# The last attention stage cut into two tiles, the first placed beside the latent attention

**Trace summary.** One profiled execution on the slowest core, in us unless ns is written; L12 is line 12 of the kernel. 1 busy time (PEld: TensorE's weight loads), 2 busy tenths in 40 slices (PEclk: granted clock), 3 DMA queues, 4 the chain that ended last, 5 costly groups with the idle time before them and its releaser, 6 DMA issues.

```text
span 460.1 us, 8339 instructions
## 1 busy us (share of the span) xinstructions
PE 416.4 (90%) x3405; PEld 316.8 (69%) x3405; DVE 242.1 (53%) x482; ACT 212.3 (46%) x481; POOL 86.2 (19%) x79
## 2 busy tenths in 40 slices
PE   8799999999998988899889899999998997887997
PEld 4577787787876564454567778887996875455666
DVE  5566665565545386322356553364275525576571
ACT  2356565484554362112125654463566632344561
POOL 2140120300000302000042924018004440040000
PEclk9899999999999999999999999999999998998999
DMA  7602009100002797114492200201600021000000
GB/s 222 216 1 93 2 2 404 77 0 1 1 4 93 289 430 303 43 29 167 137 393 116 94 0 1 91 1 43 234 1 1 1 110 74 0 2 1 1 1 24
DMA packets 6682, 42.63 MB, mean 93 GB/s; under 512 B 817, under 2 KB 1457, under 8 KB 3826
## 3 DMA queue, kind: packets, MB, share of 16 engines
q1 hardware_dynamic: 6642, 42.06, 24.2%
HBM read 41.80 MB, written 0.26 MB: 91 GB/s over the span
## 4 chain that ended last, share of the span: by engine, by line
PE 69%; DVE 20%; ACT 6%; issue 3%; POOL 1%; DMA 1%; DVEq 0%; ACTq 0%
PE ps L505 60%; PE ps L641 3%; DVE work L1693 3%; PE ps L947 2%; DVE nmax L1935 2%; DVE ctxN L1700 1%; PE ps L1171 1%; DVE arena L2069 1%; ACT wide L1361 1%; ACT work L1444 1%; DVE keyS L1645 1%; DVE probT L1693 1%; DVE probT_low L1645 1%; DVE stats L1629 1%; ACT probT_high L1258 1%
## 5 line engine op out<-in xcount | busy, mean ns | idle before, releaser
L440 POOL TENSOR_TENSOR ctxT_parts<-wide,ctxT_parts 128x512 fp32r<-128x512 f32 x24 | 32.1, 1375 | 99.5 <-DVE ctxT_parts L1650 99.5
L1693 DVE CUSTOM_DVE_ANT_0 work<-ps,fside 128x1024 f32<-128x1024 f32 x24 | 29.2, 1221 | 38.9 <-PE ps L505 38.9
L1258 ACT ACTIVATE ctxN<-ps 128x512 f32<-128x512 f32 (+1 forms) x37 | 22.2, 599 | 50.1 <-PE ps L641 42.4
L505 PE MATMUL ps<-ctxT_parts,qp_high 128*128 128x512 f32 x128 | 38.2, 401 | 0.0
L1935 DVE TENSOR_REDUCE nmax<-ps 128x1 f32<-128x1024 f32 x16 | 19.5, 1219 | 31.7 <-PE ps L505 31.7
L505 PE MATMUL ps<-cst 128*128 128x512 bf16 (+1 forms) x126 | 34.4, 406 | 0.0
L505 PE MATMUL ps<-probT_high,natural 128*128 128x256 f32 x256 | 33.1, 286 | 0.9 <-ACT probT_high L1258 0.9
L505 PEld LDWEIGHTS ps<-probT_high,natural 128*128 128x128 f32 x256 | 31.2, 191 | 3.8 <-issue 3.8
L1258 ACT ACTIVATE arena<-ps 128x512 f32<-128x512 f32 (+2 forms) x31 | 17.9, 576 | 28.9 <-PE ps L505 28.9
L1295 ACT ACTIVATE work<-work,nmax 128x1024 f32<-128x1024 f32 x24 | 27.6, 1151 | 2.9 <-DVE nmax L1693 2.7
L505 PE MATMUL ps<-ctxT_parts,wkv_high 128*128 128x512 f32 x64 | 21.6, 419 | 7.2 <-DVE keyS L1645 4.8
(11 more groups left out here) (250 smaller groups left out, 878.7 us busy)
## 6 DMA issues: line engine op xcount, KB each, us to landing
ring<-in_experts SPq DMA_DIRECT2D x3, 2176.0 KB, 10.8
wide<-in_experts SPq DMA_DIRECT2D x3, 2176.0 KB, 17.1
wide<-in_ctxT SPq DMA_DIRECT2D x6, 1024.0 KB, 5.2
arena<-in_experts SPq DMA_DIRECT2D x2, 2176.0 KB, 10.0
ring<-in_ctxN SPq DMA_DIRECT2D x3, 1024.0 KB, 9.1
wide<-in_ctxT SPq DMA_DIRECT2D x4, 512.0 KB, 6.2
wide<-in_w_f SPq DMA_DIRECT2D x1, 2048.0 KB, 9.3
ring<-in_w_f SPq DMA_DIRECT2D x1, 2048.0 KB, 7.4
```

Source lines behind the costliest of these rows:

```text
L440: ins = nc.gpsimd.tensor_tensor(ctxT_parts[:, b % 2, 0, c, at], ctxT[:, b % 2, 0, c, at], ctxT_parts[:, b % 2, 1, c, at].bitcast(F32), ALU ...
L505: return nc.tensor.matmul(out, lhsT, rhs, start=start, stop=stop, **kw)
L1258: return nc.scalar.activation(out, in_, ACT.Copy, **kw)
L1693: nc.vector.tensor_tensor_reduce(out=work_a[u % 4], in0=banks(2 * (u % 2), 2), in1=fside[:], scale=-1.0, scalar=BIG, op0=ALU.add, op1=ALU. ...
```

**Timings so far.**

| | us |
|---|---|
| median of 3 runs (457.1 to 463.18) | 462.63 |
| the profiled execution's own time | 461.89 |
| its span in the trace | 460.1 |
| TensorE busy (matmul) | 416.4 (90%) |
| VectorE busy | 242.1 (53%) |
| ScalarE busy | 212.3 (46%) |
| GpSimd busy | 86.2 (19%) |
| chain that ended last, by engine | PE 69%, DVE 20%, ACT 6%, issue 3% |

**Reference program.**

```python
x = x + _L0_xattn_ref(...)   # and two more layers before these
x = x + _L1_xattn_ref(_layernorm(x), ctx_1024, ...)   # stage 3 (c): 8 heads of 64, 1024 keys
x = x + _L1_attn_ref(_layernorm(x), ...)              # stage 4 (e): 16 heads, keys through a latent of 64
x = x + _L1_ffn_ref(_layernorm(x), ...)               # stage 5 (f): the two branches below, summed

# stage 4 (e)
latent_kv = (k + v) @ W_down_kv
k_rec, v_rec = latent_kv @ W_up_k, latent_kv @ W_up_v
attn = softmax(clip(clip(q k_rec^T * scale) * decay));  out = (attn @ v_rec) @ Wo

# stage 5 (f), dense branch: 8 heads of 64
Q, K, V = jnp.split(jnp.einsum('bth,hnd->bntd', X, wqkv), 3, axis=-1)
Q, K = _rope(Q, pos, 32, 10000.0), _rope(K, pos, 32, 10000.0)
att = softmax(where(causal, Q K^T / sqrt(64), -inf));   out = (att @ V) @ wo
# stage 5 (f), routed branch: the same with its own weights, on the 8 rows of each
# head with the highest router score, each row's output times sigmoid(score)
```

**Modification.** Stage f is written as functions of a tile. Tile 0 gets PSUM banks 0 to 3 and tile 1 banks 4 to 7; the latent attention's tile 1 moves to banks 4 to 7, and some SBUF places move with it. The router product and the first two projection groups of tile 0 are issued between the terms of the last pair's values in c, the other steps of tile 0 between those of tile 1 of e, and tile 0's output product after the norm of tile 1 of f. The values' weights of f are loaded and split earlier, by a transfer of their own; the query and key weights' high parts are copied one pair earlier. The rotation is done in halves of 16 heads. `WIDE` of stages 4 and 5 becomes empty: the unit that took one exponential over 512 columns, with a subtraction and a sum on VectorE, takes eight of 64 columns on ScalarE like the others. The fillers of this part go from 66 matmuls to 24. The diff is cut to its core.

```diff
-Y_BANK = {(0, 0): 0, (0, 1): 1, (1, 0): 0, (1, 1): 1, (2, 0): 6, (2, 1): 7, (3, 0): 7, (3, 1): 1, (4, 0): 7, (4, 1): 1, (5, 0): 4, (5, 1): 5}
-LN_BANK = {(0, 0): 6, (0, 1): 7, (1, 0): 6, (1, 1): 7, (2, 0): 6, (2, 1): 7, (3, 0): 2, (3, 1): 3, (4, 0): 7, (4, 1): 3, (5, 0): 7, (5, 1): 6}
+Y_BANK = {(0, 0): 0, (0, 1): 1, (1, 0): 0, (1, 1): 1, (2, 0): 6, (2, 1): 7, (3, 0): 7, (3, 1): 4, (4, 0): 7, (4, 1): 6, (5, 0): 0, (5, 1): 4}
+LN_BANK = {(0, 0): 6, (0, 1): 7, (1, 0): 6, (1, 1): 7, (2, 0): 6, (2, 1): 7, (3, 0): 2, (3, 1): 3, (4, 0): 7, (4, 1): 5, (5, 0): 7, (5, 1): 7}
 Y_ORDER = ((0, 0), (0, 1), (1, 0), (1, 1), (2, 0), (2, 1), (3, 0), (4, 0), (3, 1), (4, 1), (5, 0), (5, 1))
 LN_ORDER = ((0, 0), (0, 1), (1, 0), (1, 1), (2, 0), (2, 1), (3, 0), (3, 1), (4, 0), (5, 0), (4, 1), (5, 1))
 Y_AT = {key: n + 1 for n, key in enumerate(Y_ORDER)}
 LN_AT = {key: n + 1 for n, key in enumerate(LN_ORDER)}
-KQ_BANK, V_BANK, SC_BANK, PT_BANK, PV_BANK = (7, 2), (7, 3), ((7, 7), (4, 5)), ((7, 7), (0, 2)), ((7, 7), (6, 7))
-WIDE = {1: (1, 3), 4: (3,), 5: (3,)}
+KQ_BANK, V_BANK, SC_BANK, PT_BANK, PV_BANK = (7, 6), (7, 7), ((7, 7), (4, 5)), ((7, 7), (6, 7)), ((7, 7), (4, 5))
+F_BANK = (0, 4)
+WIDE = {1: (1, 3), 4: (), 5: ()}
...
-        flat_e = w_c[:, 0:8 * P]
+        flat_e = w_c[:, 2 * KC * INNER:2 * KC * INNER + 8 * P]
...
-        uT = arena[:, 5120:5120 + KC * 2 * P].rearrange("p (c r) -> p c r", c=KC)
+        uT = w_c[:, 0:KC * 2 * P].rearrange("p (c r) -> p c r", c=KC)
...
+            sp.wait_ge(n_low, 4)
+            sp.dma_start(ring[:, WF_QK + WF_O:WF_QK + WF_O + WF_V], d["w_f"][:, WF_QK:WF_QK + WF_V]).then_inc(wv_in, 16)
             sp.wait_ge(c_u, PAIRS_C)
-            sp.dma_start(ring[:, WF_QK:WF_QK + WF_V + WF_O], d["w_f"][:, WF_QK:]).then_inc(wf_in, 16)
+            sp.dma_start(ring[:, WF_QK:WF_QK + WF_O], d["w_f"][:, WF_QK + WF_V:]).then_inc(wf_in, 16)
...
-            rstd_of(4, [1])
-            rstd_of(5, [1])
-            pool.wait_ge(wvf_high, 1)
             for c in range(KC):
+                pool.wait_ge(wvf_high, c + 1)
                 for h in range(2):
                     at = slice(h * INNER, (h + 1) * INNER)
                     ins = nc.gpsimd.tensor_tensor(wvf_parts[1][:, c, at], wv_f[:, c, at], wvf_parts[0][:, c, at].bitcast(F32), ALU.subtract)
             ins.then_inc(wvf_low, 1)
+            rstd_of(4, [1])
+            rstd_of(5, [1])
...
+            def f_project(t, g):
+
+                if g == 0:
+                    pe.wait_ge(xn_low, TT + t + 1)
+                    pe.wait_ge(wqk_low, KC)
+                if (t, g) == (1, 3):
+                    pe.wait_ge(f_rtr, 2)
+                mm_split(bank(F_BANK[t] + g), lambda a, c: xnT_parts[:, a, c, t * P:(t + 1) * P],
+                         lambda a, c: wqk_parts[a][:, c, g * INNER:(g + 1) * INNER], KC).then_inc(f_qk, 1)
+
...
+            def f_transposes(t):
+
+                pe.wait_ge(f_rot, 2 * t + 2)
+                pe.wait_ge(f_growr, t + 1)
+                src = qk_f[:, t].rearrange("p g h -> p (g h)")
+                for g in range(16):
+                    last = nc.tensor.transpose(bank(F_BANK[t] + g // 4)[:, g % 4 * P:(g % 4 + 1) * P], src[:, g * P:(g + 1) * P], ident)
+                    if g % 4 == 3:
+                        last.then_inc(f_qkT, 1)
+
+            def f_values(t, g):
+
+                pe.wait_ge(wvf_low, 1)
+                pe.wait_ge(f_qkTr, 4 * t + 3 + g)
+                mm_split(bank(F_BANK[t] + 2 + g), lambda a, c: xnT_parts[:, a, c, t * P:(t + 1) * P],
+                         lambda a, c: wvf_parts[a][:, c, g * INNER:(g + 1) * INNER], KC).then_inc(f_v, 1)
+
+            def f_scores(t):
+
+                pe.wait_ge(f_qkTr, 4 * (t + 1))
+
+                mm(bank(F_BANK[t] + 1), const("headparity")[0:E, :], negp[:, t].rearrange("p r k -> p (r k)"), True, False)
+                for flip in range(2):
+                    for r in range(PAIR8):
+                        for u in range(2):
+                            for e in range(2):
+                                kind = e ^ flip
+                                b = 2 * t + u
+                                at = (r * 2 + u) * S
+                                last = mm(bank(F_BANK[t] + kind)[e * S:(e + 1) * S, at:at + S],
+                                          qkT_f[e * D64:(e + 1) * D64, 8 * kind + r, b * S:(b + 1) * S],
+                                          qkT_f[e * D64:(e + 1) * D64, 8 * kind + 4 + r, b * S:(b + 1) * S],
+                                          kind == 0, kind == 0 or (r == PAIR8 - 1 and u == 1))
+                last.then_inc(f_sc, 1)
+
...
+                if last_pair:
+                    f_route(0)
+                    f_project(0, 0)
+                    f_project(0, 1)
                 if i == 6:
                     e_values(0, 0)
                 c_values(i, 2)
@@ -1124,130 +1228,47 @@
             for r in range(PAIR8):
                 if r == 2:
                     c_out(PAIRS_C - 1)
+                    f_gates(0)
                 pe.wait_ge(c_oT, PAIRS_C - 1 + r // 2)
                 last = mm(dst, oT[:, r, P:2 * P], wo_c[:, r, :], False, r == PAIR8 - 1)
             last.then_inc(y_ready, 1)
-            keep_clock(6, 4)
+            f_project(0, 2)
             norm_transposes(4, [1])
-            keep_clock(2, 4)
+            f_project(0, 3)
             e_queries_keys(1)
+            f_transposes(0)
             e_scores(1, 0)
             e_scores(1, 1)
+            f_values(0, 0)
             e_values_in(1)
-            keep_clock(30, 6)
+            f_values(0, 1)
+            f_scores(0)
+            keep_clock(4, 6)
             e_transposes(1, 0)
             e_transposes(1, 1)
-            pe.wait_ge(xnT_ready, LN_AT[5, 0])
+            f_prob_transposes(0)
             e_values(1, 0)
             e_values(1, 1)
-            keep_clock(2, 3)
+            f_prob_transposes(1)
             e_out(1)
-
-
-            keep_clock(6, 5)
+            f_outputs(0)
+            keep_clock(4, 7)
             norm_transposes(5, [1])
...
+            f_route(1)
+            f_out(0)
+            for g in range(4):
+                f_project(1, g)
+            f_gates(1)
+            keep_clock(4, 2)
             f_transposes(1)
-            f_values(0)
+            f_values(1, 0)
+            f_values(1, 1)
             f_scores(1)
-            f_values(1)
...
+            keep_clock(12, 2)
+            f_prob_transposes(2)
+            f_prob_transposes(3)
+            f_outputs(1)
+            f_out(1)
...
+                        for n in range(4):
+                            wqk_high_part(n)
                 else:
                     c_probT(2 * i)
                     c_o_out(i - 1)
                     c_probT(2 * i + 1)
-                    norm_copy(5, [0])
-                    wqk_high_part(2)
-                    wqk_high_part(3)
+                    act.wait_ge(wv_in, 32)
+                    copy(wvf_parts[0][:, 0], wv_f[:, 0]).then_inc(wvf_high, 1)
+                    f_norm_copy(0)
+                    copy(wvf_parts[0][:, 1], wv_f[:, 1]).then_inc(wvf_high, 1)
+                    f_sigmoid(0)
                 c_uT_out(i)
                 if i == 4:
                     e_values_out(0)
             c_o_out(PAIRS_C - 1)
 
 
+            f_project_out(0, 0)
+            f_project_out(0, 1)
+            f_project_out(0, 2)
             norm_copy(4, [1])
+            f_project_out(0, 3)
             e_queries_keys(1)
+            for g in range(4):
+                f_transposes_out(0, g)
             e_exp(1, 0)
+            f_values_out(0, 0)
             e_values_out(1)
             e_exp(1, 1)
+            f_values_out(0, 1)
+            f_exp(0)
+            f_exp(1)
             e_transposes_out(1)
...
+            f_probs_out(0)
+            f_outputs_out(0)
+            f_norm_copy(1)
+            f_sigmoid(1)
+            for g in range(4):
+                f_project_out(1, g)
+            for g in range(4):
+                f_transposes_out(1, g)
+            f_values_out(1, 0)
+            f_values_out(1, 1)
+            f_exp(2)
+            f_exp(3)
+            f_probs_out(1)
+            f_outputs_out(1)
...
+            def f_rotate(t, h):
+
+                dve.wait_ge(f_qkr, 4 * t + 2 * h + 2)
+                at = slice(16 * h, 16 * h + 16)
+                x1, x2 = qk_f[:, t, at, 0:16], qk_f[:, t, at, 16:32]
+                c_b, s_b = (v.unsqueeze(1).broadcast_to([P, 16, 16]) for v in (cos, sin))
+                if t:
+                    dve.wait_ge(f_rot, 2 * t + h)
+                nc.vector.tensor_tensor(rot[:, 0, at, :], x1, c_b, ALU.mult)
+                nc.vector.tensor_tensor(rot[:, 1, at, :], x2, s_b, ALU.mult)
+                nc.vector.tensor_tensor(rot[:, 2, at, :], x1, s_b, ALU.mult)
+                link(nc.vector.tensor_tensor(rot[:, 3, at, :], x2, c_b, ALU.mult))
+                nc.vector.tensor_tensor(x1, rot[:, 0, at, :], rot[:, 1, at, :], ALU.subtract)
```

(190 more changed lines are left out.)

96 lines of the change are left out of this document (14 added, 82 removed).

**Effect.** The edit cost 1.7% of the run time.

The kernel takes longer: 468.69 us in the median of 10 runs (467.23 to 473.55), against 463.44 us (457.1 to 464.18) of the kernel before. The ratio is 1.017, with a 95% interval of 1.012 to 1.022, some 8 us; the two medians lie 5.3 us apart. So the size of the loss is known to a few us only, its sign is clear. The likeliest time was said to be 455.5 us and the range ended at 464.

A forecast was written before the change was run, and what follows sets the result against it. The chain through TensorE, VectorE and ScalarE was taken to bound the last 82 us. The last stage's 16.8 us less, minus 7.3 for the latent chain and 3.8 for groups and routing, led to 455.5 us, range 446 to 464.

The forecast's parts named there:

- the work ahead of it: Before the last stage: the latent attention 7.3 us longer, projection groups and routing among the cross attention's values 3.8 us more.
- The last stage for one tile: After the latent output product: tile 1 alone was estimated at 40.7 us against 57.5 for both tiles, 16.8 less.
- the fillers' 15.9 us of busy time: In the last 82 us: TensorE looks busy, but 15.9 us of it are fillers.
- half of 5.6 us: Last stage, tile 1 alone: its transposes were estimated at 2.8 us, half of 5.6.
- The same sum: Last stage, tile 1 alone: the terms from norm to residual and store, adding up to 40.7 us.
- Copy and rotation: Last stage, tile 1 alone: the step between the four projection groups and the transposes, 2.6 us.
- Masks, exponentials and normalisings: Last stage, tile 1 alone: two of each, between scores and probability transposes, 5.6 us.
- The latent chain: Latent attention: 7.3 us given back, as tile 0's rotation, masks and exponentials stand ahead of its steps.
- The first two projection groups and the router among the cross attention's last values: End of the cross attention: groups add 3.4 us on a busy TensorE, routing 0.4, so 3.8.
- The way to the other side: Latent attention: strict order on ScalarE and VectorE costs some 18 us instead of 7, giving 467 us.

**Why the prediction was wrong.**

455.5 us was forecast, 446 to 464, as the last stage for one tile alone would be 16.8 us shorter and the work ahead of it 11.1 us longer. 468.69 us was measured.

The main cause of the slowdown is the lost TensorE clock. With nothing changed but the fillers (matmuls whose result nobody reads), 88 in place of 24, the changed kernel took 462.97 us in place of 468.69; the ratio to the kernel before fell from 1.017 to 1.005. The second cause is the order of the latent chain: with that alone mended it took 465.70 us (4 runs, not clear of noise by itself). With both mended it took 458.75 us, a ratio of 0.992 (0.989 to 0.996), whose interval lies apart from the 1.001 to 1.008 of the kernel with the fillers alone. The direction of the forecast was that of the kernel with neither fault.

Point by point:

- **The last stage for one tile, said to be 40.7 us in place of 57.5.** This is the step that failed. From the latent output product's end to the end of the span it took 51.6 us. No term of the sum asked at what clock it would run. TensorE sat idle for 4.1 us before the transposes and for 2.6 and 1.7 us before the probability transposes, the clock fell to 0.50, and the products behind cost almost twice their time: transposes 3.68 us against 1.97 with fillers, first values 2.04 against 1.17, last probability transposes 1.12 against 0.66, values product 1.99 against 1.16, output product 6.63 against 3.69. That is 6.8 us in sum; the whole stretch became 6.3 us shorter with the fillers. The forecast named the fillers' 15.9 us of busy time and gave their removal, 66 to 24, no term. With 88 fillers back these products ran at full speed. The kernel before held a sign of it: its transposes, taken as half of 5.6 us, were in fact 3.60 us for the first tile at a clock of 0.56 to 0.59, behind 3.2 us of idle TensorE, and 1.97 for the second.
- **The same sum, at full clock.** With fillers the tail took 45.2 us, still 4.5 more than the 40.7 forecast. Two terms were too small. Copy and rotation: 2.6 said, 5.4 measured from the last projection to the transposes, as VectorE's copy of the gates (the router's factors) waited for a product behind all four projection groups and both halves of the rotation came after it. With the first half put ahead of that copy the stretch shrank by 1.3 us. Masks, exponentials and normalisings: 5.6 said, 8.2 measured from the end of the scores to the last probability transposes; two units of eight exponentials took 5.42 us on ScalarE, 2.7 a unit.
- **The latent chain, said to be 7.3 us longer.** It was 9.8 us longer (33.3 against 23.5). The mechanism was right: its transposes' copy on ScalarE waited for both of tile 0's exponentials, until 5.5 us behind the transposes' end. A wait that the forecast didn't have is the 2.4 us of TensorE for tile 0's probability transposes ahead of the output product. With the latent steps put first the chain took 25.5 us. The missing 2.5 us are in part the clock again (0.50 from 410 to 420 us); with fillers alone the stretch took 31.6 us.
- **The first two projection groups and the router among the cross attention's last values, said to be 3.8 us.** The stretch became 4.5 us longer; 1.0 us of it was TensorE's wait for the low parts of the weights from GpSimd.
- **The way to the other side** was said to be strict order alone, at 467 us. The time was near, but that is luck: the order accounts for the smaller part, 3.0 us in the median when it was mended alone, against 5.7 for the fillers, and the latent chain became 9.8 us longer and not 18.

Said in one sum, of last stage, latent chain and groups: -16.8 + 7.3 + 3.8 = -5.7 us was forecast (rounded there to 6 to 7, while 455.5 lies 7.1 us under the 462.63 known then); -5.8 + 9.8 + 4.5 = +8.5 us is what the two profiled executions show. The profiled one after the change was longer than most, and the medians differ by 5.3 us.

Fewer fillers don't cost 8 us by themselves: the old kernel with 24 of them took 462.07 us against 461.42, a ratio of 1.003 whose interval (0.9992 to 1.007) holds 1. The clock fell to about 0.7 in the latent stretch there too and made it 1.7 us longer, while the last stage, with two fillers less on its path, became 1.1 us shorter. In that stage the kernel before lost the clock for the first tile's transposes only; the tile-wise order put idle time of 0.8 to 4.1 us in front of the last tile's transposes, both its probability transposes, its values product and its output product. That this is what tells the two orders apart is read from the traces; no run tested it alone.

The Trainium skill, in TensorE: Matmul & The Clock Gate, section "What's actually happening", says that the throttled clock is the default state and activity releases it, between 1.2 and 2.4 GHz. By that, filling the gaps must give the products their speed back; the traces agree, with 0.50 at 410 to 420 us after the change and 1.00 in the same stretch with fillers.

Left open: how much of the exponentials' split counts. With one wide exponential per tile and stage back, the trace was 3.4 us shorter and the median 0.2 us. Also open is the time of the mended kernel with fewer fillers: with the rotation's first half put ahead, the transposes stood 1.2 us behind 18 of them.

**What to carry to other kernels.**

Work that is cut into tiles to overlap better leaves its last tile alone, and a lone chain has gaps; price each product behind a gap at the clock that the gap will leave it, before counting the overlap as gained. Fillers that stand in waits look free to remove and aren't, where large products follow; nor are they free to add, where the wait behind them can become shorter than they are. And where two chains share engines in strict order, let the steps of the chain that ends last stand first on every engine; one copy queued behind the other chain's exponentials came 5.5 us late.

**What the runs showed of the hardware.**

**Small exponentials.** One over 64 columns with its sum took 0.33 us from start to start on ScalarE, so 2.7 us for 512 columns; one over all 512, without the sum, took 0.61 us in the kernel that has it back, and VectorE then took 0.69 us for its subtraction and 0.68 us for its sum.

**VectorE beside GpSimd.** The four `TENSOR_SCALAR` of the router, 8x128, in two tiles of the same kernel, first while GpSimd split weights (the last of the four began at 382.7 us, behind it, and took 0.27 us) and then with GpSimd idle:

```profile
L2053 DVE TENSOR_SCALAR arena<-arena,cst 8x128 f32<-8x128 f32 x4 | 2.9, 769 | 0.0
```
```profile
377.46 5.08 POOL L497 TENSOR_TENSOR wvf_low<-ring,wvf_high 128x512 fp32r<-128x512 f32 x4
```
```profile
L2053 DVE TENSOR_SCALAR arena<-arena,cst 8x128 f32<-8x128 f32 x4 | 0.9, 270 | 0.0
```

769 ns against 270 ns in the mean. The Trainium skill, in SBUF — State Buffer, section "Who interferes with whom", puts such a loss down to a port pair that the two engines share and that one of them holds alone. The two means fit it. ScalarE kept its times beside GpSimd: a copy of 128x256 from PSUM took 0.38 us at 374.23, with GpSimd splitting weights, and 0.38 us at 422.57, with GpSimd idle.
